# Splitting two of five row groups ahead of a graph sum and three while it runs

### What does this kernel compute?

```python
x = x + relu(segment_sum((ln(x) @ W)[src] * norm, dst) + b)   # norm = dinv[src] * dinv[dst], with self loops
```

### Which lines change?

DVE splits groups 0 and 1 behind quads 5 and 8, where they also stood before, then makes seven quads in a row, splits group 2 behind quad 15, makes three more quads (`SPARE`), and splits groups 3 and 4. ACT scales group 1 behind quad 2, group 2 behind quad 8, and groups 3 and 4 behind quad 15. On PE the products of zeros go from the head of the first quarter (six) to behind quad 8 (five), and the quads 16 to 31 are laid into the first two quarters by a table, `LATER`: none behind the first three parts, two behind the fourth, and so on; all stand ahead of the last part.

```diff
+        SPARE = 3
+        LATER = (0, 0, 0, 2, 0, 1, 0, 1, 2, 2, 2, 2, 2, 1, 1, 0)
@@ first_quads_dve
-            for q in range(AHEAD):
+            for q in range(AHEAD + SPARE):
                 quad_dve(dve, q)
-                if q >= 5 and q % 3 == 2:
-                    low_rows_dve(dve, step, q // 3 - 1)
+                if q == 5:
+                    low_rows_dve(dve, step, 0)
+                if q == 8:
+                    low_rows_dve(dve, step, 1)
+                if q == AHEAD - 1:
+                    low_rows_dve(dve, step, 2)
+            low_rows_dve(dve, step, 3)
             low_rows_dve(dve, step, 4)
@@ first_quads_act
             for q in range(AHEAD):
                 quad_act(act, q)
-                if q % 3 == 2 and q < 14:
-                    g = q // 3 + 1
-                    scaled_rows_act(act, g)
-                    if g < HIGH_BY_ACT:
-                        high_rows_act(act, g)
+                if q in (2, 8):
+                    scaled_rows_act(act, 1 + q // 8)
+            scaled_rows_act(act, 3)
+            scaled_rows_act(act, 4)
@@ DVE, the quads while the sum runs
-                            if b * QB + s + AHEAD < QUADS:
+                            if AHEAD + SPARE <= b * QB + s + AHEAD < QUADS:
                                 quad_dve(dve, b * QB + s + AHEAD)
@@ PE
                     for q in range(AHEAD):
                         quad_pe(pe, q)
+                        if q == 8:
+                            idle_products(0, 5)
...
                             if b == 0:
-                                if s == 0:
-                                    idle_products(0, 6)
                                 quarter_pe(pe, b, s // 8, s % 8)
-                            if b * QB + s + AHEAD < QUADS:
+                            if b == 0 and s < AHEAD:
+                                for q in range(sum(LATER[0:s]), sum(LATER[0:s + 1])):
+                                    quad_pe(pe, AHEAD + q)
+                            elif b * QB + s + AHEAD < QUADS:
                                 quad_pe(pe, b * QB + s + AHEAD)
```

More of the change, by code:

```diff
@@ L623, in build @@
         HIGH_BY_ACT = 1
+        SPARE = 3
+        LATER = (0, 0, 0, 2, 0, 1, 0, 1, 2, 2, 2, 2, 2, 1, 1, 0)
+        assert sum(LATER) == AHEAD and HIGH_BY_ACT == 1
         def high_rows_act(act, g):
```

### What did one profiled run look like?

The page is one execution under the profiler, slowest core; times in us unless marked ns, Lnnn a source line. Parts: engine busy times, 40 slices in busy tenths (PEclk is TensorE's granted clock), DMA queues, the critical chain, the costliest instruction groups (busy, mean ns, idle before and its releaser), DMA issues.

```text
span 1295.3 us, 20244 instructions
## 1 busy us (share of the span) xinstructions
PE 1217.2 (94%) x7463; PEld 843.0 (65%) x7463; DVE 578.8 (45%) x1595; ACT 484.6 (37%) x1189; POOL 200.6 (15%) x205
## 2 busy tenths in 40 slices
PE   3599999989999999999999999999999998989996
PEld 2377777845558644457777644457777777878885
DVE  5968777567764511322333422331224747223221
ACT  5765666267743697750000000100212343222221
POOL 3000000023310000000000000000000133577764
PEclk7599999999999999999999999999999989999998
DMA  6132133400004055567555445579755656566663
GB/s 193 27 128 89 48 120 128 158 15 1 1 1 130 23 161 152 154 152 148 127 128 128 129 152 153 153 169 199 160 128 144 198 170 194 123 146 149 148 148 66
DMA packets 256969, 159.98 MB, mean 124 GB/s; under 512 B 172832, under 2 KB 243951, under 8 KB 256732
## 3 DMA queue, kind: packets, MB, share of 16 engines
q1 hardware_dynamic: 245788, 143.58, 39.9%
q0 software_dynamic: 11072, 14.97, 6.6%
HBM read 82.15 MB, written 36.35 MB: 91 GB/s over the span
## 4 chain that ended last, share of the span: by engine, by line
PE 57%; DMA 6%; issue 2%; DVE 2%; POOL 1%; POOLq 0%; ACT 0%; ACTq 0%; DVEq 0%
PE bank L1029 21%; PE bank L1015 21%; PE bank L2511 5%; PE bank L2376 4%; DMA out<-weights,first_places 4%; PE bank L1050 2%; PE bank L1665 2%; DMA out<-weights,agg_in_out 1%; PE bank L1917 1%; PE bank L2364 1%; POOL out L2626 0%; PE bank L1907 0%; DVE bnbuf L828 0%; DMA normed<-rows_and_gates,agg_in_out 0%; DVE weights L2068 0%
## 5 line engine op out<-in xcount | busy, mean ns | idle before, releaser
L1029 PE MATMUL bank<-weights 128*128 128x512 f16 x1250 | 270.5, 379 | 1.9 <-issue 1.9
L1015 PE MATMUL bank<-weights,agg_in_out 128*128 128x320 f16 (+1 forms) x2000 | 268.6, 296 | 0.0
L1015 PEld LDWEIGHTS bank<-weights,agg_in_out 128*128 128x128 f16 x2000 | 195.7, 98 | 70.4
L1029 PEld LDWEIGHTS bank<-weights 128*128 128x128 f16 x1250 | 122.1, 98 | 149.5 <-issue 2.7
L1156 PE MATMUL bank<-weights,agg_in_out 128*128 128x320 f16 (+1 forms) x1000 | 160.3, 297 | 1.6 <-ACT weights L543 1.6
L844 POOL TENSOR_TENSOR shift<-shift,rstd 128x5 f32<-128x5 f32 x15 | 3.7, 248 | 859.4 <-ACT rstd L849 859.4
L543 ACT CAST weights<-bank 128x500 f16<-128x500 f32 x157 | 111.9, 723 | 66.2 <-PE bank L532 66.2
L2344 ACT ACTIVATE weights<-bank,weights 128x128 f32<-128x128 f32 (+1 forms) x156 | 56.0, 411 | 167.1 <-PE bank L2376 163.4
L2511 PE MATMUL bank<-weights 128*128 x448 | 110.8, 394 | 2.7 <-ACT weights L2344 2.4
L2376 PE MATMUL bank<-wk,weights 128*128 128x128 f32 (+1 forms) x624 | 107.3, 326 | 3.4 <-DMA weights<-in_L_ffn_W 3.2
L1156 PEld LDWEIGHTS bank<-weights,agg_in_out 128*128 128x128 f16 x1000 | 91.9, 98 | 26.5 <-issue 2.4
(11 more groups left out here) (428 smaller groups left out, 1463.0 us busy)
## 6 DMA issues: line engine op xcount, KB each, us to landing
weights<-counts_source_target SPq DMA_DIRECT2D x50, 800.0 KB, 4.6
counts_source_target<-weights SPq DMA_DIRECT2D x5, 4000.0 KB, 13.9
weights<-in_L_ffn_W SPq DMA_DIRECT2D x39, 512.0 KB
weights<-in_L_ffn_W SPq DMA_DIRECT2D x4, 1024.0 KB, 5.7
residual<-in_x SPq DMA_DIRECT2D x4, 640.0 KB, 5.2
rows_and_gates<-normed SPq DMA_DIRECT2D x1, 1980.0 KB, 9.7
out<-residual SPq DMA_DIRECT2D x1, 1792.0 KB
first_rows_and_gates<-normed SPq DMA_DIRECT2D x1, 1320.0 KB, 7.3
```

The costliest lines, as they stand in the source:

```text
L1015: last = nc.tensor.matmul(bank, source[:, 5 * k + c, part * F + fh * P:part * F + fh * P + P], MB[:, k, c, h * HALF:h * HALF + w], start=( ...
L1029: last = nc.tensor.matmul(ps[j][:, :], MB[:, k, c, j * P:(j + 1) * P], source[:, 5 * k + c, :], start=(k == 0 and c == 0), stop=(k == 4 an ...
```

### How long did it take before?

| | |
|---|---|
| device time, median of 3 | 1296.37 us (1293.04 to 1297.68) |
| the profiled execution | 1297.08 us, its span 1295.3 us |
| PE busy | 1217.2 us, 94% of the span |
| DVE, ACT, POOL busy | 578.8, 484.6, 200.6 us |
| granted TensorE clock, mean | 0.971 of 2.4 GHz |

### What happened to the run time?

The edit saved 0.51% of the run time.

| | before | after |
|---|---|---|
| median of 6 runs each, on one chip | 1297.03 us | 1290.96 us (1290.43 to 1292.07) |
| profiled execution, its span | 1297.08, 1295.3 us | 1290.60, 1288.9 us |

The ratio is 0.9949, with a 95% interval of [0.9932, 0.9967]: 0.51% faster, just on the line of 0.5%, with the interval on both sides of it. Forecast were 1290.4 us, within 1286.9 to 1293.8 us.

What follows compares the result with a forecast made beforehand. DVE's last split was taken to fix product 40, and PE's work the rest: -5.52 + 0.65 - 1.06 = -5.9 us, so 1296.37 - 5.9 = 1290.4 us, within 1286.9 to 1293.8 us.

Steps and rivals of the forecast that it cites:

- What bounds: DVE sets the pace from 40 to 60 us, PE from 80.36 to 254 us; DVE's last split decides product 40.
- Product 40 at 62.87 instead of 68.39 us: First quarter on PE: the first product needing DVE's last split comes right behind it, 5.52 us earlier.
- Three more quads behind it: On PE, 13 instead of 10 quads stand behind product 40, costing 0.65 us.
- the wait at the third quarter: PE's 1.06 us wait for quad 31's copy by ACT goes, as that quad now stands ahead of the last part.
- ACT: Scaled rows of groups 3 and 4 are ready 0.7 and 1.0 us before DVE asks, so these waits cost nothing.
- third rival: ACT, with both last scalings behind quad 15's copy, is late and not the split: 1291.9 us; 7%.
- three waits: PE waits between 53.0 and 62.9 us, about 1.0, 1.4 and 1.3 us; no fall of the clock taken.
- The clock falls in the waits: First rival: PE's clock drops between 58 and 63 us, losing 2.1 to 3.4 us: 1292.5 to 1293.8 us; 8%.
- the row at 1140 us: From 1140 to 1142 us PE stood still with granted clock 1.00, taken as evidence against a fall in the waits.
- the fall at 1048 us: Evidence for the first rival: the clock fell there with PE busy 0.38 of a us.
- The start was lucky before: Second rival: a later clock rise costs the kernel before up to 1.3 us more; gain 6.5 to 7.2 us; 24%.

Runs made afterwards that it cites:

- two quads between: Changed kernel with two quads instead of three between the splits of groups 2 and 3; median 1290.54 us, ratio 0.9942 to the kernel before.
- GpSimd: Changed kernel with the casts of groups 2 to 4 on GpSimd and four quads between the splits; ratio 0.9963 to the kernel before.
- longer split, wait filled: Changed kernel with group 4's casts made three times over and nine products of zeros ahead of product 40; ratio 0.9993 to the kernel before.
- no zeros: Changed kernel without its five products of zeros behind quad 8; ratio 0.9959 to the kernel before.
- an early clock: Kernel with two quads between the splits, with two products of zeros behind quad 15 replacing five behind quad 8; ratio 0.9975 to the kernel before.
- second profile: Changed kernel run again with the same code, on the same chip as another run; 1292.02 us, ratio 0.9960 to the kernel before.

### Why was the prediction right?

- **What bounds.** Right. In every run with DVE's new order in which PE kept 2.4 GHz behind product 40, the mark moved with the end of the last split: -0.67 us plus 0.22 for a quad (two quads between), +1.1 (GpSimd, split end 60.25 + 3.43 = 63.68 instead of 62.64 us), +2.3 (longer split, wait filled), nothing (no zeros, an early clock).
- **Product 40 at 62.87 instead of 68.39 us.** 62.70 us. Against the first quad of each profile that is 5.53 us earlier, forecast 5.52.
- **Three more quads behind it, the wait at the third quarter.** From product 40 to the third quarter 11.97 us before, 74.28 - 62.70 = 11.58 us after: 0.39 us less, forecast 0.41 (1.06 - 0.65).
- **ACT.** Its margin at the last split was 1.07 us, forecast 1.0. The third rival did not occur; no run took that margin away.
- **The three waits.** The one mis-sized step. The quarter began at 1.2 GHz, as the text allowed for; the wait ahead of product 30, put at 1.4 us, then shrank to some 0.1 us, and product 40's was 1.06 instead of 1.3 us. It cost nothing, as the text said it would not.
- **"The clock falls in the waits".** It did not fall, but the prediction's argument does not show why. The clock held through 1.06 us here and 1.05 us in the second profile, 1.28 us (zeros behind quad 15) and 1.37 us (GpSimd's casts), and fell after 2.58 and 3.17 us, with 1.63 us as the price in the first. The prediction argued from the row at 1140 us, where PE stood without a fall. PE stood 3.27 us there, and in the fall at 1048 us, which the prediction weighed by PE's busy share, it stood only 1.36 us; both rows are from PE's timeline of the kernel before:

```profile
1049.73 3.77 PE L2511 MATMUL bank<-weights 128*128 x8 [1.36 <-ACT weights L2344]
...
1142.51 0.66 PE L2364 MATMUL bank<-ident,normed 128*128 128x128 f32 x4 [3.27 <-DMA normed<-rows_and_gates,agg_in_out]
```

So the length of a wait alone does not decide, and neither row was a safe guide; how often the clock falls after waits of about 1 us is not known beyond these profiles. The Trainium skill's account (TensorE: Matmul & The Clock Gate, "HAM oscillation — how this bites in real kernels") of a clock lost in waits between bursts is borne out by the waits of 2.58 and 3.17 us, and not by the one of 3.27 us.

- **"The start was lucky before".** Left open. There is one profile of the kernel before, with a rise 4.2 us after its start; in the other kernels without zeros right ahead of the quarter they came 2.9 to 4.7 us into it, never at 6.8. The rival's own upper end was also too high: with 6.8 us low the changed kernel, by the prediction's own working, reaches product 40 0.6 us late, so the gain would be 6.6 and not 7.2 us. The 0.3 us behind 248 us and the tail's spread were not traced to a cause either.

### What carries over to other kernels?

Where one engine feeds another, list what each product needs first, and give the feeder the order in which the waiting engine can go on longest; change both orders together, since either alone was worth at most 1.8 of 5.9 us here. Follow the path to the one hand-over that decides (here the last split to product 40): time won ahead of it turns into a wait, time lost on it comes through in full, plus the clock where that falls in the wait (1.63 us here). When whole runs spread by several us, compare two marks within the stage.

### What did the runs show of the hardware?

Products of zeros raised the clock without use. With two quads between the splits the five behind quad 8 did raise it; windows of that kernel:

```profile
48.00:50.00 2.00, 1.18 (x12) 0.67 (x12) 2.00 (x7) 2.00 (x5) 0.00 (x0) 0.98 0.00 0
50.00:52.00 2.00, 1.25 (x12) 0.79 (x12) 2.00 (x7) 2.00 (x5) 0.00 (x0) 0.87 0.00 0
52.00:54.00 2.00, 0.90 (x7) 0.47 (x6) 1.97 (x9) 2.00 (x5) 0.00 (x0) 0.50 0.00 0
```

It was back at 1.2 GHz before the first quarter, with PE busy 1.25 and 0.90 of 2 us in between and no wait of PE above 0.45 us from the zeros to the fall: here too no long wait was needed. The same five products raised the clock in five profiles of seven, and not in the two of the unmoved changed kernel, though PE's order up to there was the same in all seven. What decides it no run shows; such a burst can't be relied on.
